# A graph network kernel with float32r hop tables, byte strips and 15 dense batches

### What does this kernel compute?

```python
h = jnp.maximum(_layernorm(x), 0.0)
Xs = h[src]
msg = jnp.where((edge_type == 0)[:, None], Xs @ W_data.T + b_data, Xs @ W_control.T + b_control)
x = x + relu(segment_sum(msg, dst) + (h @ W_self.T + b_self))
h = jnp.maximum(_layernorm(x), 0.0)
deg = segment_sum(ones, dst)
norm = rsqrt(deg)[src] * rsqrt(deg)[dst]      # 0 where deg is 0
v, out = h, h
for _ in range(2):
    v = segment_sum(v[src] * norm[:, None], dst)
    out = out + v
x = x + out / 3
```

### Which lines change?

The dense batches go from 12 to 15 (48 to 60 tiles), so fewer slots are left in a hop. The table is held in SBUF as two float32r parts of 128 columns. For hop 1 it is made in place during pass 0 and is not stored or loaded in parts; for hop 2, whole float32 rows are read back in 14 pieces at the end of hop 1, and ScalarE and VectorE part them. The strips are stored as bytes. In a hop they come in pieces of 14 blocks (ring of 8), ScalarE casts each piece to float32r (ring of 3), and TensorE multiplies 14 blocks at a time by 256 columns. The edges' local rows are held as 16-bit integers; several tiles share the space of others.

```diff
-DENSE_BATCHES = 12
+DENSE_BATCHES = 15
 DENSE_TILES = DENSE_BATCHES * NODE_BLOCKS
-PAIR_TILES = 8
-SPLITS = 3
-HALVES = 2
-PIECES = 7
-STEP_BLOCKS = 7
-DENSE_SLOTS = 101
+PAIR_TILES = 9
+PARTS = 2
+STEP_BLOCKS = 14
+COUNT_RING = 8
+STRIP_RING = 3
+RELOAD_BLOCKS = 7
+RELOAD_RING = 6
+LATE_RELOADS = 2
+RELOADS_AT_ONCE = 3
+STAGE_WORDS = 11264
+DENSE_SLOTS = 77
...
-    parts = [nc.dram_tensor(f"parts{n}", (total * NODE_BLOCKS, P, SPLITS * P), BF16, kind="Internal").ap() for n in range(HOPS)]
...
-    strips = nc.dram_tensor("strips", (DENSE_TILES, P, real_blocks, P), BF16, kind="Internal").ap()
+    strips = nc.dram_tensor("strips", (DENSE_TILES, P, real_blocks, P), U8, kind="Internal").ap()
...
+        table_parts = sbuf("table_parts", [real_blocks, PARTS, P], F32R)
+        strip_ring = sbuf("strip_ring", [STRIP_RING, STEP_BLOCKS, P], F32R)
...
+        count_strips = [region(real_blocks * P // 4, U8, start=table_words + n * real_blocks * P // 4)
+                        .rearrange("p (b n) -> p b n", b=real_blocks) for n in range(2)]
+        quad_hot = [region(QUAD * real_blocks * CELL // 2, BF16).rearrange("p (w n) -> p w n", w=QUAD) for _ in range(2)]
...
+        reloaded = [region(reload_words, start=table_words + n * reload_words) for n in range(RELOAD_RING)]
+        assert RELOAD_RING * reload_words <= STRIP_RING * piece_words
+        counts_ring = [region(piece_words // 4, U8, start=table_words + STRIP_RING * piece_words + n * piece_words // 4)
+                       .rearrange("p (b n) -> p b n", b=STEP_BLOCKS) for n in range(COUNT_RING)]
+        reloaded += [region(reload_words) for _ in range(LATE_RELOADS)]
...
+        reloads = real_blocks // RELOAD_BLOCKS
+
+        def reload_batches(piece):
+            return range(piece * RELOAD_BLOCKS // NODE_BLOCKS, ((piece + 1) * RELOAD_BLOCKS - 1) // NODE_BLOCKS + 1)
+
+        def slot_stored(s):
+            return next(slot for slot, batch in events[1] if batch == s) + 4
+
+        reload_slot = []
+        for piece in range(reloads):
+            start = max(slot_stored(s) + 1 for s in reload_batches(piece))
+            reload_slot.append(max(start, DENSE_SLOTS + piece // RELOADS_AT_ONCE, reload_slot[-1] if piece else 0))
+        assert reloads == 2 * RELOAD_RING + LATE_RELOADS and reload_slot[-1] + 1 < hop_groups + LAST
+
...
-                    if splits:
-                        sp.wait_ge(split_ready, n + 1)
-                        sp.dma_start(parts[k][s * NODE_BLOCKS:(s + 1) * NODE_BLOCKS].rearrange("b p f -> p b f"),
-                                     split[:, n % 2, :, :, :].rearrange("p b n f -> p b (n f)")).then_inc(split_stored[n % 2], 16)
...
-                def load_strip(k, tile, half):
-                    nth = ((k - 1) * DENSE_TILES + tile) * HALVES + half
-                    if nth >= 2 * HALVES:
-                        sp.wait_ge(tile_made if half == HALVES - 1 else strip_used, nth // HALVES - 1)
-                    first, end = half * real_blocks // HALVES, (half + 1) * real_blocks // HALVES
-                    sp.dma_start(strip_ring[tile % 2][:, first:end, :], strips[tile][:, first:end, :]
-                                 ).then_inc(strip_in[nth % (2 * HALVES)], 16)
-
-                def load_table(k, piece):
-                    if k > 1 and piece < PIECES - 1:
-                        sp.wait_ge(table_used, (k - 2) * (PIECES - 1) + piece + 1)
-                    elif k > 1:
-                        sp.wait_ge(tile_made, (k - 1) * DENSE_TILES)
-                    first, end = piece * real_blocks // PIECES, (piece + 1) * real_blocks // PIECES
-                    sp.dma_start(table_parts[:, first:end, :], parts[k - 1][first:end].rearrange("b p f -> p b f")
-                                 ).then_inc(table_in[piece], 16)
+                    sp.dma_start(strips[tile], count_strips[tile % 2]).then_inc(strips_stored[tile % 2], 16)
+
+                def load_counts(number):
+
+                    tile, piece = divmod(number % steps_per_hop, steps_per_tile)
+                    place = number % COUNT_RING
+                    if number >= COUNT_RING:
+                        sp.wait_ge(strip_cast, number - COUNT_RING + 1)
+                    sp.dma_start(counts_ring[place], strips[tile][:, piece * STEP_BLOCKS:(piece + 1) * STEP_BLOCKS, :]
+                                 ).then_inc(counts_in[place], 16)
+
+                def reload(piece):
+                    for s in reload_batches(piece):
+                        n = event_of[1][s]
+                        sp.wait_ge(table_stored[n % 2], 16 * count_of(n + 1, 2, n % 2))
+                    if piece < RELOAD_RING:
+                        sp.wait_ge(strip_used, steps_per_hop)
+                    elif piece < 2 * RELOAD_RING:
+                        sp.wait_ge(reload_low, piece - RELOAD_RING + 1)
+                    first = piece * RELOAD_BLOCKS
+                    sp.dma_start(in_blocks(reloaded[reload_place(piece)], RELOAD_BLOCKS),
+                                 tables[2][first * P:(first + RELOAD_BLOCKS) * P, :].rearrange("(b p) f -> p b f", p=P)
+                                 ).then_inc(reload_in[reload_place(piece)], 16)
 
...
-                        for piece in range(PIECES):
-                            load_table(k, piece)
-                            if piece < 2 * HALVES:
-                                load_strip(k, piece // HALVES, piece % HALVES)
                     for i in range(slots_of(k) + LAST):
                         if k == 0:
                             for quad in quads_of_slot(i - 1) if i else ():
                                 if quad % QUADS == QUADS - 1:
                                     store_strip(quad // QUADS)
+                            if i == groups + 1:
+                                for parity in range(2):
+                                    sp.wait_ge(strips_stored[parity], 16 * (DENSE_TILES // 2))
+                                for number in range(COUNT_RING):
+                                    load_counts(number)
                         elif i < hop_groups:
                             for j in steps_of_slot(i):
-                                tile, within = divmod(j, steps_per_tile)
-                                if (within + 1) % (steps_per_tile // HALVES) == 0 and tile + 2 < DENSE_TILES:
-                                    load_strip(k, tile + 2, (within + 1) // (steps_per_tile // HALVES) - 1)
+                                if step_number(k, j) + COUNT_RING < HOPS * steps_per_hop:
+                                    load_counts(step_number(k, j) + COUNT_RING)
+                        if k == 1:
+                            for piece in reloads_of_slot(i):
+                                reload(piece)
...
-                    columns = held(s)
+                    first, blocks = s * NODE_BLOCKS, held(s)
                     act.wait_ge(scaled_ready, n + 1)
-                    if n >= 2:
-                        act.wait_ge(split_stored[n % 2], 16 * (n // 2))
-                    act.copy(split[:, n % 2, 0:columns, 0, :], in_blocks(scaled[:, n % 2, :])[:, 0:columns, :]).then_inc(high_ready, 1)
-                    act.wait_ge(left_ready, n + 1)
-                    act.copy(split[:, n % 2, 0:columns, 1, :], in_blocks(left[:, :])[:, 0:columns, :]).then_inc(middle_ready, 1)
+                    act.copy(table_parts[:, first:first + blocks, 0, :], in_blocks(scaled[:, n % 2, 0:blocks * P], blocks)).then_inc(high_ready, 1)
 
...
-                    act.copy(strip_ring[tile % 2][:, :, w * CELL:(w + 1) * CELL],
+                    act.copy(count_strips[tile % 2][:, :, w * CELL:(w + 1) * CELL],
                              wide[:, nth % CELL_BANKS, 0:real_blocks * CELL].rearrange("p (b n) -> p b n", n=CELL)
                              ).then_inc(strip_kept, 1)
+
+                def cast_counts(number):
+                    place = number % COUNT_RING
+                    act.wait_ge(counts_in[place], 16 * (number // COUNT_RING + 1))
+                    if number >= STRIP_RING:
+                        act.wait_ge(strip_used, number - STRIP_RING + 1)
+                    if number == steps_per_hop:
+                        act.wait_ge(reload_low, 2 * RELOAD_RING)
+                    act.copy(strip_ring[:, number % STRIP_RING], counts_ring[place]).then_inc(strip_cast, 1)
+
+                def part_high(piece):
+                    place, first = reload_place(piece), piece * RELOAD_BLOCKS
+                    act.wait_ge(reload_in[place], 16 * (1 if piece < RELOAD_RING or piece >= 2 * RELOAD_RING else 2))
+                    act.copy(table_parts[:, first:first + RELOAD_BLOCKS, 0, :], in_blocks(reloaded[place], RELOAD_BLOCKS)).then_inc(reload_high, 1)
 
...
+                        elif k and i < hop_groups:
+                            for j in steps_of_slot(i):
+                                cast_counts(step_number(k, j))
+                        if k == 1:
```

(139 more changed lines are left out.)

24 lines of the change are left out of this document (4 added, 20 removed).

### Where does the old version spend its time?

The page is one execution under the profiler, slowest core; times in us unless marked ns, Lnnn a source line. Parts: engine busy times, 40 slices in busy tenths (PEclk is TensorE's granted clock), DMA queues, the critical chain, the costliest instruction groups (busy, mean ns, idle before and its releaser), DMA issues. The chain is left out here.

```text
span 5250.2 us, 53737 instructions
## 1 busy us (share of the span) xinstructions
PE 3786.4 (72%) x20277; PEld 2504.1 (48%) x20277; DVE 1828.0 (35%) x3161; ACT 809.3 (15%) x1912; POOL 3248.9 (62%) x3452
## 2 busy tenths in 40 slices
PE   6345666656666666666578888888876888888887
PEld 3343444444444444434445555555554555555555
DVE  7114565555655655656501111111120111111111
ACT  4002333333333333333200000000000000000000
POOL 2666666666666666666455665666656666666665
PEclk9555655555555555555578898999877888988897
DMA  5222334333333343333555565555546555555553
GB/s 175 58 55 85 130 129 135 129 127 128 129 133 121 130 139 120 133 124 129 189 207 182 182 203 183 184 190 195 184 139 234 187 174 175 179 182 170 185 179 105
DMA packets 323659, 802.83 MB, mean 153 GB/s; under 512 B 63270, under 2 KB 235313, under 8 KB 292675
## 3 DMA queue, kind: packets, MB, share of 16 engines
q1 hardware_dynamic: 214211, 576.48, 30.9%
q0 software_dynamic: 108320, 222.45, 15.3%
q10 hardware_dynamic: 864, 0.39, 0.0%
HBM read 578.75 MB, written 220.32 MB: 152 GB/s over the span
## 5 line engine op out<-in xcount | busy, mean ns | idle before, releaser
L755 POOL DMA_INDIRECT rows<-hop_table,index x1706 | 1622.1, 951 | 1058.1 <-issue 467.2
L755 POOL DMA_INDIRECT rows<-typed_table,index x1661 | 1591.5, 958 | 890.5 <-issue 481.9
L1065 PE MATMUL wide<-big 128*128 128x384 bf16 x9408 | 1764.3, 340 | 320.3 <-issue 310.3
L1065 PEld LDWEIGHTS wide<-big 128*128 128x128 bf16 x9408 | 944.2, 102 | 1068.3 <-issue 547.4
L957 PE MATMUL sums_bank<-hot,rows 128*128 128x80 f32 x6734 | 1190.1, 349 | 233.6 <-issue 174.1
L957 PEld LDWEIGHTS sums_bank<-hot,rows 128*128 128x128 f32 x6734 | 1180.1, 266 | 277.8 <-issue 267.4
L1028 PE MATMUL wide<-big 128*128 128x392 bf16 x1536 | 605.1, 486 | 782.7 <-ACT big L886 432.4
L1393 DVE TENSOR_TENSOR sums<-sums_bank,sums 128x80 f32 x422 | 101.2, 240 | 2326.3 <-remote 1409.0
L886 ACT CAST big<-wide 128x392 bf16<-128x392 f32 x1536 | 646.1, 502 | 1415.8 <-PE wide L1028 682.7
L1028 PEld LDWEIGHTS wide<-big 128*128 128x128 bf16 x1536 | 149.0, 109 | 1197.1 <-ACT big L886 612.9
L1429 DVE TENSOR_TENSOR big<-count_up,big 128x1568 bf16<-128x1568 f32 x384 | 680.9, 1773 | 0.0
(11 more groups left out here) (139 smaller groups left out, 916.5 us busy)
## 6 DMA issues: line engine op xcount, KB each, us to landing
big<-strips SPq DMA_DIRECT2D x192, 1568.0 KB
strips<-big SPq DMA_DIRECT2D x48, 3136.0 KB
rows<-hop_table,index POOLq DMA_INDIRECT x1706
rows<-typed_table,index POOLq DMA_INDIRECT x1661
parts<-split SPq DMA_DIRECT2D x50, 384.0 KB
big<-parts SPq DMA_DIRECT2D x14, 1344.0 KB, 6.7
hop_table<-scaled SPq DMA_DIRECT2D x50, 256.0 KB
resid<-xin SPq DMA_DIRECT2D x50, 256.0 KB
```

Of the source, the lines that this page charges most:

```text
L755: pool.indirect_dma_start(out=rows[:, o % RING, c, :], out_offset=None, in_=tables[k], in_offset=bass.IndirectOffsetOnAxis(ap=index[:, chu ...
L1065: last = pe.matmul(wide[:, nth % 4, 0:SPLITS * P], strip_ring[tile % 2][:, b, :], table_parts[:, b, :], start=(b == 0), stop=(b == real_bl ...
```

### What were the times without the change?

| what | value |
|---|---|
| median of 3 runs | 5225.22 us |
| the profiled execution's own time, and its span | 5252.04 us, 5250.2 us |
| TensorE busy, matmuls | 3786.4 us (72%), 20277 |
| GpSimd busy | 3248.9 us (62%) |
| VectorE busy | 1828.0 us (35%) |
| ScalarE busy | 809.3 us (15%) |
| mean granted TensorE clock | 0.721 |
| DMA moved | 802.83 MB, mean 153 GB/s |
| L1429, L1426: VectorE one-hots of the strips, each x384 | 680.9 us and 259.8 us |
| L886: ScalarE copies of strip cells, x1536 | 646.1 us |

### Faster or slower?

Change in run time: -6.2%.

The changed kernel takes 4895.94 us (median of 9 runs, 4868.19 to 4917.18) against 5221.88 us: 0.9377 of the time before, 95% interval 0.9354 to 0.94. The profiled executions lie outside the timed ones, at opposite ends (5252.04 us against 5202.14 to 5237.21 before, 4865.89 us against 4868.19 to 4917.18 after), so their traces differ by 386 us where the medians differ by 326 us.

A forecast was written before the change was run, and what follows sets the result against it. TensorE was taken to bound the hops. From 5225 us, 450 us less for both hops and 30 us less for table loads, plus 50 us in pass 0, gave about 4795 us, with a range of 4600 to 5010 us.

The forecast's parts named there:

- that TensorE's work alone set the length of a slot: In the hops, TensorE sets the end: a slot is 9.3 us dense, 2.35 us sparse sums, 1.7 us idle, 13.3 us.
- the hops came out nearly right: Each hop: 77 slots of 13.3 us plus 5 short ones, 1075 us against about 1300 us; 450 us less in both.
- 108 ns: In the hops, a dense matmul of 256 columns takes 108 ns: one pass over them and a hidden weight load.
- The granted clock: TensorE in the hops: the dense work of a slot was priced at a granted clock of 0.89.
- the idle time: TensorE in the hops: 1.7 us idle in each slot, as in the kernel before.
- Table loads: Start of hop 1: table loads go, 30 us less; the reload before hop 2 costs about what the old one did.
- Pass 0: A quarter more strip work in pass 0; GpSimd holds the pace and most of the extra fits, so 50 us added.
- ScalarE: Casts in the hops: about 1.7 us each, 9.2 us a slot, under TensorE's 13.3 us but close within a burst.
- The sum: Whole kernel: 5225 - 450 (hops) - 30 (table loads) + 50 (pass 0) = about 4795 us.
- The other side of the forecast: In the hops, float32r streams at half the bfloat16 rate, 216 ns a matmul; kernel near 6200 us; chance of slower 0.06.

### Why was the prediction right, and which of its terms were wrong?

**The main cause: three batches less to gather, at slots that had room for them.** The time fell to 0.9377 of what it was because each hop has 82 slots instead of 106, and the slots grew only from 12.4 to 13.5 us. With the 15 dense batches but the old price of a block (384 bfloat16 columns for each dense matmul), the kernel took 4988.08 us, 0.9544 of the kernel before; with the float32r block on top 4878.51 us, 0.9331, on the same chip. So of the 6.7 per cent, 4.6 come with the move and 2.1 from the cheaper block behind it. The byte strips, the casts and the table kept in SBUF are in both kernels. Together with the cheaper block, but with 12 batches, they took 0.9968 on another chip: without the move there is almost nothing to gain there. On that chip too the move is the larger part: 15 batches, with part of each cast left out, took 0.9557.

**The step that did not hold: that TensorE's work alone set the length of a slot.** The prediction read 688 busy us of 800 as a bound and priced each slot as TensorE's work plus 1.7 us idle. At full clock that work was 46.6 x 162 ns plus 1.9 us of sparse sums, 9.4 us of a 12.4 us slot; the rest was idle time and work at a lower clock. TensorE did hold the gathers up for part of the time (GpSimd waited for its sums 103.4 of 700 us, 1.8 us a slot), so it was a limit, but not the only one. Three runs show the room. With only one of each 14 dense matmuls a slot still took 11.34 us, TensorE at a clock of 0.50. With 1.8 us less dense work than before (12 batches and the cheaper block) it stayed at 12.44 us, clock 0.83. With 4.8 us more (15 batches at the old 162 ns a block) it rose by only 1.9 us, to 14.3 us, and TensorE ran 700 of 700 us at a clock of 1.00. Added up as in the prediction, even at full clock, that last slot would be 12.4 us of blocks, 2.35 us of sums and 1.7 us idle, some 16.4 us.

**That the hops came out nearly right is partly luck.** The forecast was 1075 us a hop; measured were 1109 and 1094 us. A float32r matmul of 256 columns costs 123 ns (8.64 us / 70), not 108 ns. The granted clock rose to 0.95, where the sum kept 0.89, and the idle time fell from 1.7 to 1.4 us a slot (81 of 800 us). So 76.4 x 108 / 0.89 = 9.3 us of dense work became 76.4 x 123 / 0.95 = 9.9 us; with 2.3 us of sums and 1.4 us idle that is 13.6 us, where 13.3 us were forecast and 13.5 us measured. What float32r costs over bfloat16 (111 ns in a burst) is not what bounds the hop: with the cast shortened in both, bfloat16 took 5029 us and float32r 5015 us on one chip. At full clock TensorE's own work in a slot is now 76.4 x 123 ns + 1.9 us = 11.3 us, as long as the slot with hardly any dense work; the remaining 2.2 us are waits and the slower clock behind them.

**Table loads: 30 us expected, nothing gained.** From the first sums of hop 1 to the next group of sums passed 41 us before (2613.3 to 2654.6 us) and 51 us after (2660.7 to 2711.8 us). The loads are gone there (the DMA engines were 0.94 busy before and 0.22 after), but the dense matmuls still come singly, and at the end wait 11.32 us for a cast. In both kernels GpSimd issues the first 40 gathers of the hop in one run of 49.7 us (2599.2 to 2648.9 us, and 2649.3 to 2699.0 us), and TensorE's second group of sums starts only after that run. With one of each 14 dense matmuls it started within it (2668.7 us, in a run to 2690.3 us), so it seems to be the dense matmuls that are held up there. What holds them up was not tested; that the loads set the start of the hop is not borne out.

**Pass 0: right.** 50 us were added; it ends 47 us later (2613 to 2661 us), with gathers at 66 per 100 us instead of 69. With 12 batches again it ended at 2611 us.

**ScalarE: right.** A cast was put at 1.7 us and takes 1.685 us. With half of each piece left uncast, the kernel took 4860.68 us, against 4878.51 us.

**The sum.** -223 - 211 + 47 = -387 us in the profiled pair, against the forecast of -450 - 30 + 50 = -430 us. 60 us of the 387 are where the two profiled executions lie beside their sets; the medians differ by 326 us. The other side of the forecast, 216 ns for a float32r matmul, did not come.

**What stays open.** The profile calls most of TensorE's gaps "issue", which names no releaser. They are there whenever its own work in a slot is near or under the floor (the 11.3 us of a slot with hardly any dense work), and gone when it fills the slot; what makes them was not isolated. Why the slot with 12 batches and the cheaper block stayed at 12.4 us instead of falling to 11.3 us is open too. It ran on another chip than the floor, and the kernels near the changed one took 0.956 to 0.962 of the kernel before on that chip, against 0.930 to 0.938 elsewhere. By that difference the cheaper block alone might gain some 2 per cent on other chips; that was not run.

### What carries over to other kernels?

A busy share is not a bound when the clock is granted: count the engine's own work at full clock (matmuls per slot times the undisturbed time of one) and hold it against the slot. Here that left 3 us of room in 12.4 us. Making the work cheaper then gained almost nothing (0.3 per cent, on the one chip where it was run), while moving more work into the slots made other slots disappear. The 24 slots that went were worth 24 x 12.4 = 298 us a hop; the hops fell by some 140 us each at the old price of a block and by some 200 us with the cheaper one (medians on one chip, with the 51 and 60 us that pass 0 grew by added back).

Measure the floor of a slot by thinning one stream. The larger of the floor and the stream was here a lower bound for the slot: it was met where the stream filled the slot (14.3 us) and fell short by 1.1 us before the change (11.3 for 12.4) and by 2.2 us after it (11.3 for 13.5), where floor and stream are equal. Adding today's idle time on top instead gave 13.3 for 13.5 us, but 16.4 for 14.3 us.

### What did the runs show of the hardware?

The granted clock rose with TensorE's work: from 2800 to 3500 us, in hop 1, its mean was 0.50, 0.83, 0.95 and 1.00 of 2.4 GHz with 5.5 (one of each 14), 46.6 and 76.4 dense matmuls of 256 columns a slot, and with 76.4 of 384 columns; the kernels ran on different chips. A stream without a break ran at 2.4 GHz for 700 us; behind gaps, sums that take 1.91 us at that clock took up to 3.54 us. In the run with bfloat16 operands and 4 of 14 blocks cast, 70 dense matmuls behind sums that were broken by five gaps of 0.28 to 0.51 us took 9.47 us: the clock was 0.50 (1.2 GHz) from 2936 to 2938 us and 1.00 again from 2939 us. Behind sums without a gap the same 70 took 7.80 us, at 1.00 throughout. The Trainium skill, "TensorE: Matmul & The Clock Gate", section "HAM oscillation — how this bites in real kernels", describes a loop whose waits for DMA make each next round start at the half clock; the trace here agrees that a burst can start at the half clock behind idle time, though its gaps are far shorter than the waits of that loop and not every burst is hit.

A float32r weight load lasts 202 ns on average in the records, a bfloat16 one 105 ns, and the matmuls follow each other at 123 and 111 ns for the same 256 columns. The Trainium skill, "TensorE: Matmul & The Clock Gate", section "Weight-path perf modes — Fast Weight Load (FWL) and DoubleRow", says that the fast load is on when the number of weights is 128 and the type is not FP32; the two durations agree with float32r being left out of it. That the load makes the 12 ns was not tested.
